# Attention, recurrence and feed-forward over eight cores: the step order of the four engine queues is replaced

## The edit

The four plans hold the same steps as before in another order; no instruction, tile or size changes. Since TensorE's plan also numbers the three-bank ring, the bank of many results changes too. The first convolutions of a chunk now come in the order k, q, v; on VectorE `conv_v 1` comes ahead of `invert 0`, and `conv_v 2` and `conv_k 2` ahead of `invert 1`, while the convolutions of chunk 3 and `pair_k 3` come behind `invert 2` and those of chunk 4 behind `invert 3`. On TensorE `k 2`, `map 2`, `map 3`, `k_tok 1`, `k_tok 2` and `gram 1` come ahead of `solved 0`, while `v 3` and `lora 4` come behind `solved 2`. On VectorE `invert 4` comes behind `right 12` instead of `right 10`.

```diff
--- before.py
+++ after.py
@@ -199,53 +199,54 @@
         edges = spike_thresholds()
 
         TENSOR_PLAN = """
-            lora 0, y 0, q 0, k 0, lora 1, v 0, y 1, gram 0, gates 0, q 1, k 1, lora 2, v_tok 0, y 2, map 0,
-            map 1, q 2, gates 1, k_tok 0, v 1, v 2, solved 0, gram 1, answer_own 0, add_state 0, v_tok 1, old 1,
-            answer_state 1, k_tok 1, solved 1, k_tok 2, k 2, answer_own 1, add_state 1, map 2, map 3, lora 3,
-            lora 4, y 3, old 2, v 3, solved 2, k 3, gates 2, add_state 2, answer_state 2, answer_own 2, gram 2,
-            old 3, oT 0, v_tok 2, solved 3, q 3, add_state 3, x2 0, answer_state 3, old 4, answer_own 3,
-            solved 4, z_tok 0, add_state 4, y 4, old 5, z 0, k_tok 3, q 4, fc0 0, solved 5, fc1 0, add_state 5,
-            gates 3, gram 3, k_tok 4, drive0 0, answer_state 4, answer_own 4, old 6, answer_state 5,
-            answer_own 5, solved 6, drive 0, add_state 6, oT 1, k 4, old 7, x2 1, v 4, k_tok 5, solved 7, oT 2,
-            answer_state 6, answer_state 7, add_state 7, x2 2, answer_own 6, answer_own 7, old 8, z_tok 1,
-            gram 4, z 1, solved 8, z_tok 2, add_state 8, fc1 1, z 2, fc0 1, fc1 2, gates 4, v_tok 3, drive0 1,
-            drive 1, old 9, oT 3, answer_state 8, answer_state 9, solved 9, v_tok 4, x2 3, add_state 9,
-            answer_own 8, answer_own 9, old 10, fc0 2, z_tok 3, solved 10, drive0 2, z 3, add_state 10, drive 2,
-            fc0 3, fc1 3, drive0 3, old 11, drive 3, solved 11, oT 4, answer_state 10, answer_state 11,
-            answer_own 10, x2 4, add_state 11, answer_own 11, k_tok 6, old 12, z_tok 4, solved 12, z 4, k_tok 7,
-            add_state 12, fc1 4, old 13, answer_state 12, answer_state 13, oT 5, solved 13, answer_own 12, x2 5,
-            add_state 13, answer_own 13, fc0 4, old 14, z_tok 5, solved 14, drive0 4, add_state 14, oT 6,
-            answer_state 14, answer_own 14, old 15, x2 6, solved 15, drive 4, answer_state 15, answer_own 15,
-            z 5, z_tok 6, fc0 5, z 6, fc1 5, fc0 6, fc1 6, oT 7, drive0 5, x2 7, drive 5, z_tok 7, drive0 6,
-            z 7, drive 6, fc0 7, fc1 7, drive0 7, drive 7"""
+            lora 0, y 0, k 0, q 0, v 0, lora 1, y 1, gates 0, v 1, gram 0, q 1, v_tok 0, lora 2, k 1, map 0,
+            y 2, map 1, v 2, k 2, map 2, map 3, q 2, gates 1, k_tok 0, k_tok 1, k_tok 2, gram 1, solved 0,
+            v_tok 1, answer_own 0, lora 3, add_state 0, old 1, answer_state 1, solved 1, add_state 1,
+            answer_own 1, v_tok 2, gates 2, y 3, old 2, solved 2, add_state 2, gram 2, old 3, answer_state 2,
+            solved 3, answer_own 2, add_state 3, answer_state 3, answer_own 3, old 4, oT 0, k 3, x2 0, solved 4,
+            q 3, z_tok 0, add_state 4, z 0, k_tok 3, lora 4, fc0 0, fc1 0, y 4, drive0 0, old 5, drive 0,
+            solved 5, oT 1, k 4, add_state 5, answer_state 4, answer_state 5, answer_own 4, q 4, answer_own 5,
+            gates 3, old 6, x2 1, solved 6, gram 3, add_state 6, v 3, old 7, oT 2, z_tok 1, solved 7, x2 2,
+            add_state 7, z 1, v 4, old 8, k_tok 4, answer_state 6, answer_own 6, solved 8, k_tok 5, z_tok 2,
+            fc1 1, answer_state 7, answer_own 7, fc0 1, z 2, add_state 8, fc0 2, fc1 2, v_tok 3, old 9,
+            drive0 1, solved 9, drive0 2, add_state 9, oT 3, answer_state 8, answer_own 8, answer_state 9,
+            answer_own 9, old 10, drive 1, solved 10, gates 4, add_state 10, drive 2, old 11, gram 4, solved 11,
+            x2 3, oT 4, add_state 11, x2 4, k_tok 6, old 12, k_tok 7, answer_state 10, solved 12,
+            answer_state 11, answer_own 10, answer_own 11, z_tok 3, z_tok 4, z 3, add_state 12, z 4, fc1 3,
+            fc0 3, fc1 4, drive0 3, drive 3, old 13, v_tok 4, solved 13, fc0 4, add_state 13, answer_state 12,
+            answer_state 13, answer_own 12, answer_own 13, old 14, drive0 4, solved 14, oT 5, drive 4,
+            add_state 14, x2 5, oT 6, answer_state 14, answer_own 14, x2 6, old 15, z_tok 5, solved 15, z_tok 6,
+            z 5, answer_state 15, answer_own 15, z 6, fc1 5, fc1 6, fc0 5, fc0 6, oT 7, drive0 5, x2 7, drive 5,
+            z_tok 7, drive0 6, z 7, drive 6, fc0 7, fc1 7, drive0 7, drive 7"""
         SCALAR_PLAN = """
-            lora 0, y 0, q 0, k 0, silu_q 0, lora 1, silu_k 0, v 0, square 0, y 1, silu_v 0, tanh 0, q 1, k 1,
-            lora 2, silu_q 1, silu_k 1, square 1, y 2, map 0, map 1, q 2, k_tok 0, v 1, place 0, tanh 1,
-            update 0, silu_v 1, v 2, silu_q 2, k_tok 1, update 1, k 2, k_tok 2, map 2, map 3, lora 3, osq 0,
-            place 1, y 3, lora 4, silu_k 2, square 2, update 2, k 3, silu_v 2, v 3, tanh 2, silu_k 3, oT 0,
-            update 3, silu_v 3, q 3, x2 0, osq 1, update 4, z_tok 0, y 4, z 0, k_tok 3, silu_q 3, q 4, update 5,
-            square 3, fc1 0, fc0 0, k_tok 4, place 2, osq 2, silu_q 4, update 6, tanh 3, drive 0, oT 1, k 4,
-            x2 1, v 4, update 7, oT 2, silu_k 4, k_tok 5, square 4, osq 3, x2 2, z_tok 1, update 8, z 1,
-            z_tok 2, fc1 1, z 2, fc0 1, fc1 2, silu_v 4, place 3, tanh 4, drive 1, oT 3, update 9, x2 3, osq 4,
-            fc0 2, z_tok 3, update 10, z 3, drive 2, fc0 3, place 4, fc1 3, drive 3, oT 4, update 11, x2 4,
-            osq 5, k_tok 6, z_tok 4, update 12, z 4, k_tok 7, fc1 4, oT 5, update 13, x2 5, osq 6, fc0 4,
-            z_tok 5, update 14, oT 6, x2 6, update 15, drive 4, z 5, osq 7, z_tok 6, fc0 5, z 6, fc1 5, fc0 6,
-            fc1 6, oT 7, x2 7, drive 5, z_tok 7, z 7, drive 6, fc0 7, fc1 7, drive 7"""
+            lora 0, y 0, k 0, q 0, silu_k 0, lora 1, silu_q 0, v 0, square 0, y 1, tanh 0, silu_v 0, v 1, q 1,
+            silu_v 1, lora 2, k 1, map 0, silu_q 1, y 2, silu_k 1, square 1, map 1, v 2, k 2, map 2, map 3, q 2,
+            k_tok 0, k_tok 1, tanh 1, place 0, update 0, silu_v 2, silu_k 2, lora 3, silu_q 2, square 2,
+            update 1, k_tok 2, osq 0, y 3, place 1, tanh 2, update 2, update 3, osq 1, oT 0, k 3, x2 0,
+            update 4, q 3, z_tok 0, z 0, k_tok 3, lora 4, fc0 0, fc1 0, y 4, place 2, silu_q 3, update 5, oT 1,
+            drive 0, silu_k 3, square 3, k 4, osq 2, q 4, x2 1, update 6, tanh 3, v 3, oT 2, update 7, z_tok 1,
+            x2 2, silu_v 3, v 4, z 1, k_tok 4, k_tok 5, z_tok 2, update 8, fc1 1, osq 3, z 2, fc0 1, fc0 2,
+            fc1 2, place 3, update 9, silu_k 4, silu_q 4, oT 3, square 4, osq 4, silu_v 4, drive 1, update 10,
+            tanh 4, drive 2, update 11, x2 3, oT 4, x2 4, k_tok 6, k_tok 7, update 12, osq 5, z_tok 3, z_tok 4,
+            z 3, z 4, fc1 3, fc0 3, fc1 4, place 4, drive 3, update 13, fc0 4, osq 6, update 14, oT 5, drive 4,
+            x2 5, oT 6, x2 6, z_tok 5, update 15, z_tok 6, z 5, z 6, osq 7, fc1 5, fc1 6, fc0 5, fc0 6, oT 7,
+            x2 7, drive 5, z_tok 7, z 7, drive 6, fc0 7, fc1 7, drive 7"""
         VECTOR_PLAN = """
-            conv_q 0, pick 0, conv_k 0, pair_k 0, conv_v 0, weigh 0, grid 0, turn 0, norm 0, conv_q 1, v_tok 0,
-            lanes 0, conv_k 1, invert 0, turn 1, pair_k 1, conv_v 1, conv_q 2, keep 0, grid 1, lanes 1, right 1,
-            v_tok 1, invert 1, keep 1, sums 0, conv_k 2, right 2, weigh 1, conv_v 2, normal 0, pair_k 2, turn 2,
-            keep 2, conv_k 3, right 3, conv_v 3, grid 2, weigh 2, keep 3, v_tok 2, right 4, conv_q 3, sums 1,
-            keep 4, pair_k 3, lanes 2, right 5, invert 2, normal 1, keep 5, conv_q 4, right 6, grid 3, sums 2,
-            turn 3, weigh 3, keep 6, spikes 0, right 7, normal 2, conv_k 4, conv_v 4, keep 7, pair_k 4, right 8,
-            sums 3, lanes 3, invert 3, v_tok 3, weigh 4, keep 8, grid 4, turn 4, normal 3, right 9, spikes 1,
-            keep 9, v_tok 4, lanes 4, right 10, invert 4, sums 4, keep 10, spikes 2, right 11, normal 4,
-            spikes 3, keep 11, sums 5, right 12, keep 12, normal 5, right 13, keep 13, sums 6, right 14,
-            normal 6, keep 14, right 15, spikes 4, sums 7, normal 7, spikes 5, spikes 6, spikes 7"""
+            conv_k 0, pick 0, conv_q 0, pair_k 0, conv_v 0, turn 0, norm 0, conv_v 1, v_tok 0, lanes 0, grid 0,
+            weigh 0, conv_q 1, conv_k 1, invert 0, pair_k 1, turn 1, conv_v 2, conv_k 2, grid 1, conv_q 2,
+            lanes 1, keep 0, v_tok 1, right 1, invert 1, sums 0, keep 1, turn 2, right 2, pair_k 2, weigh 1,
+            normal 0, keep 2, right 3, grid 2, weigh 2, keep 3, v_tok 2, sums 1, right 4, lanes 2, invert 2,
+            keep 4, conv_q 3, right 5, normal 1, conv_k 3, pair_k 3, keep 5, sums 2, right 6, spikes 0, turn 3,
+            weigh 3, keep 6, normal 2, grid 3, right 7, conv_v 3, keep 7, right 8, lanes 3, invert 3, keep 8,
+            sums 3, right 9, conv_k 4, v_tok 3, conv_q 4, normal 3, keep 9, conv_v 4, sums 4, right 10,
+            pair_k 4, spikes 1, keep 10, turn 4, normal 4, right 11, spikes 2, grid 4, keep 11, weigh 4,
+            right 12, lanes 4, invert 4, sums 5, keep 12, right 13, spikes 3, v_tok 4, normal 5, keep 13,
```

(8 more changed lines are left out.)

## What the kernel has to compute

```python
def cond(x, w, W_base, b_base, As, Bs):            # LoRA mixture, R = 16, SCALING = 2
    h = einsum('btc,erc->bter', x, As)
    return einsum('btc,oc->bto', x, W_base) + b_base + einsum('bter,eor,be->bto', h, Bs, w) * 2

def attn(x, Wq, Wk, Wv, Wb, Wo, conv_q, conv_k, conv_v, o_norm_w):   # 16 heads of 16
    beta = sigmoid(x @ Wb.T)
    q, k, v = (silu(short_conv(x @ W.T, conv)) for W, conv in ...)   # 4 causal taps
    q, k = l2norm(q), l2norm(k)
    # per head, token by token:
    #   v_new = (v_t - k_t S) * beta_t;  S = S + k_t (x) v_new;  o_t = (q_t / 4) S
    o = o * rsqrt(mean(o * o, -1) + 1e-6) * o_norm_w
    return o @ Wo.T

def cond2(x, y, weight, mask, bias):               # a weight matrix of its own per sequence
    return einsum('bnt,bot->bno', x, einsum('bg,got->bot', y, weight * mask)) + bias

def ffn(x, W_fc, W_proj):
    y = square(relu(x @ W_fc.T)) @ W_proj.T        # 256 -> 1024 -> 256
    return (spikes of 5 steps of mem = 0.9 * mem + y - reset) / 5

x = x + attn(cond(x, cond_8, ...), ...)
x = x + ffn(cond2(x, cond_8, ...), ...)
```

## Baseline

| measured | before |
|---|---|
| time, median of 3 (lowest to highest) | 260.45 us (259.38 to 261.6) |
| the profiled execution: its own time, span of its slowest core | 260.89 us, 259.1 us |
| spans of the 8 cores | 250.9 to 259.1 us |
| granted TensorE clock, mean of a core | 0.908 to 0.950 |
| TensorE matmuls busy | 218.1 us (84%) |
| VectorE busy | 161.3 us (62%) |
| ScalarE busy | 120.2 us (46%) |
| GpSimd busy | 95.9 us (37%) |
| chain that ended last | TensorE 55%, VectorE 30%, issue 8%, ScalarE 3%, DMA 2% |

### One profiled run, no edit

The page is one execution under the profiler, slowest core; times in us unless marked ns, Lnnn a source line. Parts: engine busy times, 40 slices in busy tenths (PEclk is TensorE's granted clock), DMA queues, the critical chain, the costliest instruction groups (busy, mean ns, idle before and its releaser), DMA issues.

```text
span 259.1 us, 10338 instructions; the slowest of 8 cores (250.9 to 259.1 us)
## 1 busy us (share of the span) xinstructions
PE 218.1 (84%) x4480; PEld 194.3 (75%) x4480; DVE 161.3 (62%) x368; ACT 120.2 (46%) x277; POOL 95.9 (37%) x230
## 2 busy tenths in 40 slices
PE   0586988399987998978796999889979979999991
PEld 0585876279964896978785799869967868989891
DVE  0037989995999788899577896569742202140333
ACT  0359666436648656574355355222423604256240
POOL 1007087168645074790296721700504114131100
PEclk9999997959995999999799799979975958999997
DMA  5999400000000000000000000000000000000000
GB/s 120 270 302 325 145 3 3 0 3 4 3 0 3 3 6 3 4 3 3 5 23 4 5 1 3 25 3 3 19 28 3 3 3 4 5 23 0 23 20 20
DMA packets 3932, 9.20 MB, mean 35 GB/s; under 512 B 560, under 2 KB 2224, under 8 KB 3504
## 3 DMA queue, kind: packets, MB, share of 16 engines
q1 hardware_dynamic: 3888, 8.55, 10.9%
HBM read 7.50 MB, written 1.05 MB: 33 GB/s over the span
## 4 chain that ended last, share of the span: by engine, by line
PE 55%; DVE 30%; issue 8%; ACT 3%; DMA 2%; POOL 1%; SPq 1%; DVEq 0%; ACTq 0%
PE banks L1137 9%; PE banks L1127 8%; PE banks L1017 8%; DVE prod L582 7%; PE banks L927 6%; PE banks L1046 5%; PE banks L1085 3%; DVE solve L587 3%; PE banks L1002 3%; PE banks L1109 3%; DVE acc L455 3%; PE banks L981 2%; DVE solve L571 2%; PE banks L967 2%; DVE prod L569 2%
## 5 line engine op out<-in xcount | busy, mean ns | idle before, releaser
L455 DVE SCALAR_TENSOR_TENSOR acc<-pre,col,acc 128x256 f32<-128x256 f32 (+1 forms) x90 | 33.3, 437 | 17.5 <-ACT acc L719 17.1
L927 PE MATMUL banks<-yT,WqkvT 128*128 128x256 f32 (+1 forms) x120 | 30.0, 407 | 8.8 <-DVE gate_tok L467 4.9
L302 POOL TENSOR_SCALAR by_pair<-kq,cst 128x512 f32<-128x512 f32 (+1 forms) x20 | 29.2, 1475 | 21.4 <-ACT kq L744 21.4
L1127 PE MATMUL banks<-region,WfcT 128*128 128x128 f32 x256 | 32.7, 285 | 0.0
L927 PEld LDWEIGHTS banks<-yT,WqkvT 128*128 128x128 f32 x120 | 23.2, 232 | 12.4 <-DVE gate_tok L467 5.3
L1127 PEld LDWEIGHTS banks<-region,WfcT 128*128 128x128 f32 x256 | 31.0, 199 | 0.9 <-issue 0.6
L614 DVE TENSOR_TENSOR state<-banks,cst 128x512 f32<-128x512 f32 x15 | 10.3, 690 | 27.9 <-PE banks L1046 27.5
L582 DVE TENSOR_TENSOR prod<-solve 128x64 f32<-128x64 f32 (+2 forms) x30 | 21.5, 757 | 0.2
L1046 PE MATMUL banks<-update,k_tok 128*128 128x128 f32 x120 | 18.2, 300 | 1.0 <-issue 1.0
L1017 PE MATMUL banks<-update,scores 32*32 32x16 f32 x1024 | 13.1, 185 | 7.0 <-issue 7.0
L1017 PEld LDWEIGHTS banks<-update,scores 32*32 32x32 f32 x1024 | 11.3, 112 | 9.3 <-issue 8.4
(11 more groups left out here) (112 smaller groups left out, 453.5 us busy)
## 6 DMA issues: line engine op xcount, KB each, us to landing
region<-w_map SPq DMA_DIRECT2D x1, 2048.0 KB, 13.6
WfcT<-w_fc SPq DMA_DIRECT2D x1, 1024.0 KB, 17.3
WprojT<-w_proj SPq DMA_DIRECT2D x1, 1024.0 KB, 19.6
out<-region SPq DMA_DIRECT2D x8, 128.0 KB, 1.8
WqkvT<-w_qkv SPq DMA_DIRECT2D x3, 256.0 KB, 5.8
xT<-x SPq DMA_DIRECT2D x3, 256.0 KB, 8.2
cst<-consts SPq DMA_DIRECT2D x1, 330.0 KB, 7.1
xT<-x SPq DMA_DIRECT2D x2, 128.0 KB, 6.0
```

The lines of the kernel that those rows point to most:

```text
L302: last = eng.tensor_scalar(by_pair[:, 0:n, :, at:at + HALF], kq[:, 0:n, :, i, :], const["pair"][:, pair:pair + 1], None, ALU.mult)
L455: done[a] = tick(dve.scalar_tensor_tensor(out=part, in0=pre[:, c % 2, s, a * B:(a + 1) * B, k:k + n], scalar=taps[:, s, a, k:k + 1], in1=p ...
L927: last = pe.matmul(dst[:, a * cols:(a + 1) * cols], WqkvT[:, "kqv".index(s), k, a * P:(a + 1) * P], yT[:, c % 2, k, 0:cols], start=(k == 0 ...
L1127: last = pe.matmul(dst[:, f * P:(f + 1) * P], WfcT[:, k, at:at + P], zT[:, g % 2, k * P:(k + 1) * P], start=(k == 0), stop=(k == CB - 1))
```

## Forecast, written ahead of the run

TensorE carries 218.1 of 259 us, so an order could win only from the other 41 us, about 15 us of it open; the inverses bound the early part. Sum: 260.45 - 1.5 - 3.5 = 255.5 us, range 250 to 263.

## On the chip

Change in run time: +1.2%.

The new order is slower. Over 14 runs each, the kernel with the new plans took 262.95 us (median) and the kernel before 259.65 us; the ratio is 1.0124 with a 95% interval of 1.0075 to 1.0173. Beside the kernel before once more, in a later comparison, it was 1.0171 (1.0075 to 1.0267). The forecast was 255.5 us.

A forecast was written before the change was run, and what follows sets the result against it.

The forecast's parts named there:

- The first of these terms: Stretch up to solved 2, bounded by the inverses: a net win of 1 to 2 us, summed as 1.5 us.
- The second term: Units 6 to 9, held up by invert 2: TensorE wins 3 to 4 us, summed as 3.5 us.
- Step 1: TensorE, 45 to 60 us: v 2's wait of 4.9 us for a bank would be filled with k 2, maps and key tokens.
- Step 2: VectorE ahead of invert 0: one more convolution, 2.6 us, with each inverse taking 13.6 us.
- Step 3: Start of solved 2, 83.98 us before: only some 2 us earlier, as v 3 no longer stands ahead of it.
- Step 4: Invert 2, ended at 120.9 us before: 9 to 15 us sooner, giving TensorE 3 to 4 us in units 6 to 9.
- its way to the other side: Work ahead of inverts 0 and 1 delays first units 3 to 5 us, clock falls, about 264 us; slower 0.23.
- the late fifth inverse: Invert 4, now behind right 12 on VectorE, holds up units 14 and 15; part of the 264 us case.

## Looking back

### Why the prediction was wrong

The forecast was 255.5 us, faster by 1.9%; measured was 1.24% slower. It summed a gain of 1.5 us ahead of 85 us, where the first two inverses bound the work, and one of 3.5 us behind it. The first of these terms failed, and with the wrong sign: the step that it was read from, `solved 2` of the recurrence, came 3.9 us later instead of 2 us sooner. The second term was no gain on top, but gave back what had been lost ahead of it.

**The main cause.** The first inverse, a serial run of VectorE steps that the recurrence waits for, ended at 56.2 us instead of 51.9, and the second at 83.1 instead of 77.9. Moving two GpSimd multiplications (the masks of the per-sequence weights) away from the first inverse brought its end back to 52.4 us, that of the second to 78.8 us, TensorE's wait behind the first from 7.2 to 3.7 us, and the time from 1.0124 times (1.0075 to 1.0173) that of the kernel before to 1.0027 (0.9982 to 1.0072). So the later end is worth about 1%, 2.5 us, which is most of the loss, with two intervals that just stay apart. The edit is more than an undo, since one of the two masks ran beside this inverse in the kernel before as well. With only the one mask that the change had moved beside the first inverse taken away from it, that inverse ended at 54.9 us and the ratio was 1.008 (1.0042 to 1.0117), an interval that overlaps that of the whole change; the mask then lengthened the second inverse instead, which ended at 83.4 us. What this cause does not explain is the missing gain: with the first inverse back where it was, the new order took as long as the old one, and not 1.9% less.

**Step 1, the first hole.** The prediction said that the 4.9 us for which TensorE waited between 45 and 60 us would be filled by a projection, the maps and the key tokens. That work was done sooner, ahead of 51 us, and the hole opened again behind it, 7.2 us long, at a step that waits for the same VectorE work. Its end moved from 52.5 to 58.4 us: 4.3 us for the inverse, and 1.6 us for a VectorE step, `pair_k 1`, that the new order puts between the inverse and the step that frees the bank. Moving filler ahead of a hole doesn't close it when the end of the hole moves too: TensorE's idle time from 15 to 60 us, mean of the cores, was 9.2 and 8.5 us in two profiles before and 8.6 us after.

**Step 2, the delay of the first inverse: the mis-sized term.** The prediction counted the extra convolution, 2.6 us, and took the length of the inverse as fixed at 13.6 us, that of the second one. Its end moved by 4.3 us. It started 2.6 us later, as counted, and took 16.9 instead of 15.3 us, since the change also let the second mask run beside it. In all the end came 4.3 us later, where 2.6 had been counted. The diff showed `mask 0, mask 1` in a row; the prediction didn't look at what GpSimd does while the inverse runs.

**Step 3, "solved 2 some 2 us earlier".** It began at 87.9 us instead of 84.0. The prediction had seen the two further convolutions ahead of the second inverse and still gave a gain, because a 3.8 us projection no longer stood ahead of `solved 2`. But that inverse ended 5.2 us later, and ScalarE, in its written order, placed it only behind the eviction of `y 3`. ScalarE's timeline after shows 9.5 us of standing for it:

```profile
85.80 0.84 ACT L701 ACTIVATE yT<-banks,col 128x256 f32<-128x256 f32 x2 [9.53 <-PE banks L916]
86.53 1.33 ACT L792 ACTIVATE inverse<-compact,cst 128x512 f32<-128x512 f32 x2
```

The inverse was the larger part of this. With its placing put ahead of `y 3`, TensorE's wait ahead of `solved 2` fell from 1.8 to 0.5 us, and the time, 1.015 (1.005 to 1.0249) times that of the kernel before, could not be told from that of the kernel after.

**Step 4, the second stretch.** The prediction said that the third inverse would end 9 to 15 us sooner, as some 9 us of VectorE work no longer stood ahead of it, and that TensorE would win 3 to 4 us. From the end of the second inverse to that of the third it took 31.8 instead of 43.0 us, so that much held; but the second one was 5.2 us late, and the third ended only 5.9 us sooner (115.0 instead of 120.9 us). TensorE did 4 to 5 us more work between 105 and 140 us (work here is busy time times granted clock, an estimate). But it paid back a debt. Between 60 and 105 us TensorE had done 30.1 us of work at full clock instead of 38.1, of which some 3 us had been done ahead of 60 us. A gain that the prediction added to the sum was the return of a loss that it had left out.

**The clock.** Of these 8 us only a part is idle time: between 60 and 105 us TensorE idled 8.2 us in the kernel after and 4.8 us in the second profile before, mean of the cores. The rest is the clock. Mean granted clock of the cores was 0.76 from 60 to 80 us after, and 0.98 before. The wait of 7.2 us accounts for the start of this stretch alone: the clock was at 0.50 from 58 us and back at 1.00 by 64. The longer fall lies behind waits of 0.8, 0.3 and 2.2 us at three steps of the second unit (`old 1`, `solved 1` and `add_state 1`), which the new plan has nearly in a row, where the old one had key tokens and a projection between them. The slowest core after:

```profile
68.00:73.00 5.00, 1.75 (x100) 1.33 (x99) 4.62 (x7) 4.82 (x12) 2.77 (x2) 1.00 0.01 3
73.00:83.00 10.00, 9.56 (x186) 8.86 (x187) 9.66 (x20) 1.54 (x3) 4.21 (x3) 0.51 0.01 2
```

TensorE was busy 1.75 of 5 us there and then 9.56 of 10 us at a granted clock of 0.51, about the lower of its two levels (1.2 of 2.4 GHz). In the kernel before it was busy without a gap from 60 to 76 us, at 1.00; it idled from 76 to 79 us, and the low clock behind that, 0.50 from 79 to 85 us, falls into the next stretch. With both masks moved away the three waits stayed, the clock from 60 to 80 us was 0.74, and the work from 60 to 105 us was 30.2 us, as in the kernel after. So the later inverse did not make this loss. The traces point to the filler that was used up ahead of these steps, and the sums of work to this loss as what ate the forecast gain, but no run shows either by itself.

The prediction named such a course as its way to the other side (late first units, TensorE idle ahead of `solved 2`, a lower clock, 264 us), and gave slower by over 1% a chance of 0.23. Most of this happened, except that the late fifth inverse, also named there, isn't shown to have held anything up: it ended at 201.4 instead of 182.6 us, and none of TensorE's waits behind 140 us is for it. The Trainium skill, "TensorE: Matmul & The Clock Gate", "What's actually happening", says that the clock is gated to half by default and that activity releases it; the traces agree: the clock fell behind waits, and was back at 1.00 from 84 us, behind the 9.56 busy us above.

**What stays open.** Behind 140 us the new order did 80.1 and 81.2 us of work up to 235 us, and the old one 82.3 and 86.1, so a further loss of 1 to 6 us may sit there, and how much of it is the order and how much the clock's chance isn't settled. Two kernels that joined the old early order to the new late one did not have the loss between 60 and 105 us (37.5 and 37.9 us of work), and were slow all the same (1.0234 and 1.0147), but each had a hole of 3.7 to 4.3 us of its own at the seam, so they neither show nor rule out that the late order costs time. The price of the one convolution ahead of the first inverse wasn't isolated either; putting it behind the inverse let the inverse end only 0.6 us sooner, as the second mask met another of its products, made another wait, and took 1.0282 times the time before.

### What to carry to other kernels

In a plan of fixed queues, find the serial run on one engine that the others wait for (here the inverse), and count all that the new order puts ahead of it and beside it, on every engine, before counting holes filled elsewhere. Filler work done early is no gain if the step that ends the hole comes later; and once it is used up, the next holes are bare and the clock can fall behind them. A stretch that gets better behind one that got worse may only be returning what was lost: sum the work done from the start, not the idle time of one window.

### What the runs showed of the hardware

A GpSimd multiplication of 128x1024 with both inputs in SBUF held up VectorE's multiplications that also read two SBUF tensors: two products of 128x64 took 2.65 us beside the mask of 2.36 us and 0.47 us without it, two of 128x576 took 3.73 instead of 2.21 us beside the other. The first pair ended at 47.5 us and its mask at 47.4; the second pair ended 2.0 us behind the other mask, at 53.1, about its own length without one. So the cost of VectorE work depends on what GpSimd happens to start, and the two masks cost VectorE 2.2 and 1.5 us. The Trainium skill, "SBUF — State Buffer", section "Who interferes with whom", says that a VectorE instruction with two SBUF inputs contends with a GpSimd instruction that reads SBUF and that the loser is blocked for the whole instruction; these durations agree.

TensorE's granted clock was 0.76 in the stretch from 60 to 80 us with 16.3 of 20 us busy, and 0.98 with 16.7 of 20 us busy in the kernel before (means of the cores). Nearly the same busy share came with one level of the clock or with both: the two stretches differ in what lay ahead of them and in where the waits stand, 7.2 us and then 0.8, 0.3 and 2.2 us after, and 4.9 us and then 2.4 us before. The idle time of the kernel before stands at the end of the stretch, from 76 to 79 us, and its clock of 0.50 behind that, from 79 to 85 us. The length of the first wait did not decide it: with both masks moved it was 3.7 us, and the clock from 60 to 80 us was 0.74.
